# Output projection of layer 1 moved into the program of attention 1, and one wait of TensorE dropped ahead of output projection 0

**Trace summary.** One profiled execution on the slowest core, in us unless ns is written; L12 is line 12 of the kernel. 1 busy time (PEld: TensorE's weight loads), 2 busy tenths in 40 slices (PEclk: granted clock), 3 DMA queues, 4 the chain that ended last, 5 costly groups with the idle time before them and its releaser, 6 DMA issues. The chain is left out here.

```text
span 1530.0 us, 25722 instructions
## 1 busy us (share of the span) xinstructions
PE 1394.1 (91%) x7427; PEld 1069.0 (70%) x7427; DVE 990.1 (65%) x2233; ACT 660.4 (43%) x1776; POOL 450.8 (29%) x1081
## 2 busy tenths in 40 slices
PE   4789998799999999997898999999999999999979
PEld 4578887688888888886775655565556555655557
DVE  5545554588888888886256676767676767676311
ACT  2223332355555555555013454545445454545400
POOL 2231321445544455542011222222222223231100
PEclk9989999899999999999899999999999999999989
DMA  6634330110000100000100002010100010001000
GB/s 180 151 89 120 105 95 0 32 32 17 28 18 15 31 15 30 17 0 16 29 4 16 4 12 59 15 31 16 30 14 30 14 30 14 30 15 42 16 20 21
DMA packets 48612, 55.69 MB, mean 36 GB/s; under 512 B 17704, under 2 KB 43264, under 8 KB 48544
## 3 DMA queue, kind: packets, MB, share of 16 engines
q1 hardware_dynamic: 48544, 54.91, 12.9%
HBM read 53.32 MB, written 1.31 MB: 36 GB/s over the span
## 5 line engine op out<-in xcount | busy, mean ns | idle before, releaser
L1452 DVE TENSOR_REDUCE MN<-PS 128x1 f32<-128x512 f32 (+3 forms) x384 | 209.5, 553 | 138.2 <-PE PS L1236 92.1
L1663 ACT ACTIVATE PT<-PS 128x512 f32<-128x512 f32 (+3 forms) x384 | 185.6, 490 | 256.9 <-PE PS L1219 253.7
L1255 PE MATMUL PS<-PT,V 128*65 128x512 f32 (+3 forms) x768 | 290.4, 487 | 5.0 <-ACT ROWS L1673 2.9
L1217 PE MATMUL PS<-QH,KHL 128*128 128x512 f32 (+3 forms) x384 | 202.8, 528 | 0.0
L1794 POOL TENSOR_SCALAR_AFFINE_SELECT PT<-PT 128x128 f32<-128x128 f32 x256 | 86.5, 345 | 357.6 <-ACT PT L1663 357.0
L1255 PEld LDWEIGHTS PS<-PT,V 128*65 128x65 f32 x768 | 95.1, 139 | 81.1 <-issue 53.0
L1233 PE MATMUL PS<-KHL,QH 128*128 128x512 f32 (+3 forms) x384 | 136.2, 356 | 5.0 <-DVE MN L1452 4.7
L901 ACT ACTIVATE PB<-PS,MX 128x256 f32<-128x256 f32 x128 | 60.9, 476 | 183.2 <-DVE MX L824 183.2
L1219 PE MATMUL PS<-QL,KH 65*128 65x512 f32 (+3 forms) x384 | 133.5, 348 | 0.0
L1782 POOL TENSOR_TENSOR TMP<-RAW,T 128x160 f32<-128x160 f32 x128 | 67.4, 548 | 172.8 <-DVE RAW L1464 107.7
L606 DVE TENSOR_TENSOR BIG<-BIG 128x512 f32<-128x512 f32 x48 | 39.3, 818 | 99.6 <-ACT BIG L575 90.4
(11 more groups left out here) (238 smaller groups left out, 3411.3 us busy)
## 6 DMA issues: line engine op xcount, KB each, us to landing
WR<-in_w SPq DMA_DIRECT2D x24, 384.0 KB, 3.4
ROWS<-reciprocals SPq DMA_DIRECT2D x32, 256.0 KB, 3.4
BIG<-routing_weights SPq DMA_DIRECT2D x16, 384.0 KB, 5.5
BR<-in_b SPq DMA_DIRECT2D x24, 192.0 KB, 3.5
BIG<-routing_weights SPq DMA_DIRECT2D x16, 256.0 KB, 4.8
BIG<-in_gate_t SPq DMA_DIRECT2D x8, 384.0 KB, 5.4
BIG<-in_up_t SPq DMA_DIRECT2D x8, 384.0 KB, 6.0
BIG<-in_down_t SPq DMA_DIRECT2D x8, 384.0 KB, 6.4
```

The source lines that it names most:

```text
L1217: nc.tensor.matmul(bank, KHL[:, p, j * P:(j + 1) * P], QH[:, hh, first:first + w], start=True, stop=False)
L1255: ins = nc.tensor.matmul(PS[0:HD1 + 1, B_O, first - half * 512:512], V1[:, p, j, :], PT[:, at:at + w], start=(j == 0), stop=end)
L1452: v.tensor_reduce(dst, PS[:, B_M + c % 2, 0:w], AX, ALU.max, negate=True).then_inc(m_reduced, 1)
L1663: nc.scalar.activation(PT[:, at:at + w], PS[:, B_ST + c % 3, 0:w], ACT.Exp).then_inc(expd, 1)
```

**Timings so far.**

| what | before |
|---|---|
| time, median of 3 runs (range) | 1531.14 us (1529.59 to 1531.78) |
| the profiled execution: time, span | 1531.76 us, 1530.0 us |
| TensorE (PE) busy | 1394.1 us, 91% |
| VectorE (DVE) busy | 990.1 us, 65% |
| ScalarE (ACT) busy | 660.4 us, 43% |
| GpSimd (POOL) busy | 450.8 us, 29% |
| granted TensorE clock, mean | 0.98 of full speed |

**Computes.**

```python
x = L0_attn_hidden_states
xn = _layernorm(x, axis=-1)
s = _L0_attn_ref(xn, ...)              # ends in: merged @ Wo + bo
g = _silu(_L0_ffn_ref(xn, ...))
x = x + s * g
xn = _layernorm(x, axis=-1)
s = _L1_attn_ref(xn, ...)              # ends in: o @ Wo.T + bo
g = _silu(_L1_ffn_ref(xn, ...))
x = x + s * g
return x
```

**Patch.** Output projection 1 is no longer a block of its own; each engine does its part at the end of the block of attention 1. TensorE does the first 15 pieces of tiles 0 and 1, then waits for the last head's scaling (`o_scaled`), then does piece 16 of both tiles, then the other six tiles in the order of before. The bias is not added by VectorE any more: GpSimd adds bias times gate to `X` beforehand, and VectorE has one operation less per tile (the gate times the sum, then the addition to `X`). The stores are issued in the same block.

In `begin`, TensorE's wait for the rotary tables (`t1_loaded`) is gone. VectorE's is moved from in front of `begin` to in front of the first `rope`; GpSimd keeps its own.

```diff
-        def output(tag, OT, WO, store):
...
-                    for t in range(T):
-                        dve.wait_ge(summed_o, t + 1)
-                        v.tensor_tensor(TMP[:, t % 2, 0:D], PS[:, t % 2, 0:D], BOB[:], ALU.add)\
-                            .then_inc(used_o, 1)
-                        dve.wait_ge(used_o, t + 1)
-                        link(v.tensor_tensor(TMP[:, t % 2, 0:D], TMP[:, t % 2, 0:D], G[:, t, :], ALU.mult))
-                        v.tensor_tensor(X[:, t, :], X[:, t, :], TMP[:, t % 2, 0:D], ALU.add).then_inc(x_new, 1)
...
             def _(sp):
...
-                sp.wait_ge(wo1_loaded, 32)
-                sp.wait_ge(bo1_loaded, 16)
+                for t in range(T):
+                    sp.wait_ge(out_ready, t + 1)
+                    sp.dma_start(dout[t * P:(t + 1) * P, :], X[:, t, :]).then_inc(out_stored, 16)
+                sp.wait_ge(out_stored, 16 * T)
...
             def _(pe):
...
                 def begin():
-                    pe.wait_ge(t1_loaded, 32)
                     for t in range(T):
                         out_tile(t)
...
                 step(G1 - 1, 1)
                 step(G1, 0)
+                pe.wait_ge(wo1_loaded, 32)
+                pe.wait_ge(m_reduced, NC1 * NHEAD)
+
+                def final(t, c):
+                    if c == 0:
+                        ge(pe, out_gated, t - 1)
+                    if c == NPAIR - 1 and t == 0:
+                        pe.wait_ge(o_scaled, NHEAD)
+                    ins = nc.tensor.matmul(PS[:, B_OUT + t % 2, 0:D], OT1[:, c, t * P:(t + 1) * P], WO1[c],
+                                           start=(c == 0), stop=(c == NPAIR - 1))
+                    if c == NPAIR - 1:
+                        ins.then_inc(out_summed, 1)
+                for t in range(2):
+                    for c in range(NPAIR - 1):
+                        final(t, c)
+                for t in range(2):
+                    final(t, NPAIR - 1)
+                for t in range(2, T):
+                    for c in range(NPAIR):
+                        final(t, c)
...
             def _(dve):
...
                     out_tile(6)
+                    dve.wait_ge(t1_loaded, 32)
                     rope(0, 0)
...
-                dve.wait_ge(t1_loaded, 32)
                 begin()
...
                 step(G1 - 1, 1)
                 step(G1, 0)
+                for t in range(T):
+                    dve.wait_ge(out_summed, t + 1)
+                    v.tensor_tensor(TMP[:, t % 2, 0:D], PS[:, B_OUT + t % 2, 0:D], G[:, t, :],
+                                    ALU.mult).then_inc(out_gated, 1)
+                    dve.wait_ge(out_gated, t + 1)
+                    dve.wait_ge(out_based, t + 1)
+                    v.tensor_tensor(X[:, t, :], X[:, t, :], TMP[:, t % 2, 0:D], ALU.add).then_inc(out_ready, 1)
...
             def _(pool):
...
                 step(G1 - 1, 1)
-
-        output("out1", OT1, [WO1A[:, c, :] for c in range(NPAIR // 2)] + [WO1B[:, c, :] for c in range(NPAIR // 2)],
-               True)
+                pool.wait_ge(bo1_loaded, 16)
+                for t in range(T):
+                    y = RAW1[:, t % 2, 0:D]
+                    g_.tensor_tensor(y, BOB[:], G[:, t, :], ALU.mult).then_inc(out_link, 1)
+                    pool.wait_ge(out_link, t + 1)
+                    g_.tensor_tensor(X[:, t, :], X[:, t, :], y, ALU.add).then_inc(out_based, 1)
```

More of the change, by code:

```diff
@@ L1097, in build @@
         bo1_loaded, f1_loaded = sem("bo1_loaded"), sem("f1_loaded")
+        out_summed, out_gated, out_link, out_based, out_ready, out_stored = (
+            sem("out1_summed"), sem("out1_gated"), sem("out1_link"), sem("out1_based"), sem("out1_ready"),
+            sem("out1_stored"))
+        WO1 = [WO1A[:, c, :] for c in range(NPAIR // 2)] + [WO1B[:, c, :] for c in range(NPAIR // 2)]
         n_link, xn_ready, xn_turned, xn_copied = (sem("ln1_link"), sem("ln1_ready"), sem("ln1_turned"),
```

**Effect.** New time over old: 0.9866, so faster.

The changed kernel takes 1510.06 us (median of 4 runs, 1508.77 to 1511.39) against 1530.54 us before (now 4 runs, 1529.59 to 1531.78): ratio 0.9866, 95% interval 0.9849 to 0.9883, 20.5 us less. The profiled execution took 1511.39 us with a span of 1509.7 us.

The account below looks back on a forecast made before the run. The prediction took TensorE to set the pace, standing still once at each of two places. From 1531.14 us it took 9.5 at the start of attention 1 and 11.3 at the end: 1510.3 us, 8 times in 10 between 1507 and 1515.

Parts of the forecast that it names:

- the first gain: Start of the block of attention 1: 7.5 us of wait and 2 us of lower clock go, 9.5 us in all.
- the second: End of the kernel: the idle 9.27 us, the slow 1.55 and one VectorE operation go, 11.3 us in all.
- The wait for the rotary tables: Before output projection 0: without this wait TensorE should begin near 723.6 instead of 731.10, 7.5 us sooner.
- VectorE's wait, moved to the first `rope`: Attention 1: the first rope comes long after the tables have landed, so the moved wait costs nothing.
- The first tile's excess: Output projection 0: its first tile takes 2.2 us over about 6.9, for the lower clock after idling; 2 us go.
- thirty pieces: Start of output projection 1: pieces done ahead of the last head's scaling, lasting 12.9 us, to about 1473.3.
- the idle 9.27 us: Between the last values and output projection 1: TensorE's idle time before the projection starts, all of it to go.
- The clock after the pause (1.55 us): Output projection 1: its first sixteen matmuls take 5.17 against 3.62 us, and this excess goes.
- one VectorE operation (0.46): Tail of the kernel: one VectorE operation of 0.42 us with its gap goes.
- The scaling is back 4 us before it is wanted: End of attention 1: the last head's scaling ends 4 us before the thirty pieces do, covering any slowing by GpSimd.
- The strongest way to slower: Output projection 1: without pauses TensorE is granted the lower clock, up to 55 us more, near 1566 us; slower 0.01.

**Why the prediction was right.**

It gave 1510.3 us for a measured 1510.06, by two separate gains, 9.5 us where the block of attention 1 begins and 11.3 us at the end. The traces show 9.7 and 11.0, at those places. That the total fits to 0.24 us is partly luck: the first gain was put 0.2 us too low and the second 0.3 too high, and the four runs of the changed kernel alone spread over 2.6 us.

The main cause: TensorE, which is busy 91% of the time, lost two long pauses, one in front of each output projection, and with each pause the lower clock after it. The projections begin 7.57 us (counted from the block's first load) and 9.43 us (from the end of the last head's values) sooner and then take 2.14 and 1.20 us less, 20.3 us together; the kernel became 20.5 us faster.

- *The wait for the rotary tables is worth 7.5 us, because the projection does not read them and nothing later waits for the time instead.* Right: the projection begins 0.05 us after the first load instead of 7.62. With that wait alone put back the kernel took 1519.22 us, 9.2 more. VectorE's wait, moved to the first `rope`, cost nothing, as forecast: the sine table was there by 731.44 us, and the first `rope` came at 778.03.
- *The first tile's excess is the lower clock after idling, and 2 us of it go too.* Right: 9.33 us became 7.19. This was an assumption of the prediction and is now shown: with the wait put back but filled with sixteen pieces that nothing reads, the first real tile took 7.21 us at a granted clock of 1.00; with the bare wait, 9.23 us at 0.78. The Trainium skill, page "TensorE: Matmul & The Clock Gate", section "What's actually happening", gives 1.2 GHz for the idle array and 2.4 GHz for the busy one. The trace with the bare wait agrees: the granted clock is 0.50 of full speed late in the pause and as the tile begins, and 1.00 by the tile's end, and the matmuls of that projection take 379 ns in the median and up to 792 ns in the first tile (483 ns in the first tile behind the filled wait).
- *At the end, thirty pieces need 12.9 us, more than the last head's chain of DMAs, so that chain is hidden and the idle 9.27 us go.* Right: TensorE goes on without a pause. With the projection in the same program but begun only after the scaling, the kernel took 1522.35 us, 12.3 more, with 9.39 us of idle time; so merging the programs and moving the bias, without the work done ahead, gains nothing that can be seen.
- *The clock after the pause (1.55 us) and one VectorE operation (0.46) go as well.* The operation is about right: from VectorE's first operation on the last tile to the end it is 0.36 us less than before (3.41 to 3.05), and with the bias put back on VectorE the end of the kernel became 0.49 us longer. The clock is mis-sized: the projection, from its first matmul to VectorE's first operation on the last tile, became 1.20 us shorter (57.01 to 55.81). Its first tile took 8.66 us before, 1.47 over the 7.19 us of a first tile at full clock; some 0.25 us of that is given back, since the two tiles done ahead end back to back, and the third waits until VectorE has emptied the first one's bank (emptied at 1464.84, begun at 1464.90; thirty-two pieces without a wait would have ended at about 1464.65, an estimate). With the 9.43 us by which the projection begins sooner, 1.20 and 0.36 make the 10.99 us of this end.
- *The scaling is back 4 us before it is wanted.* It was back 2.6 us before (1461.17 against about 1463.8), because the DMA that brings the sums took 3.08 us instead of 1.97; what delayed it stays open. GpSimd's operations did not lengthen the scaling itself (1.22 us, as before). The margin was enough: TensorE did not wait for the scaling.
- *The strongest way to slower, the lower clock for a projection without pauses.* It did not come: the granted clock was 1.00 from the end of the last values (1451.00 us) to the last tile (1506.65).

**What to carry to other kernels.**

Look for the pauses of the engine that is busy most of the time, and ask of each whether the work behind it needs all that it waits for: here one wait was for a table that the work does not read, the other for the last sixteenth of what it reads. Both pauses of TensorE cost more here than their length (7.6 us of wait cost 9.7, 9.4 us of wait cost 11.4), so price a long pause together with the tile behind it. When a sum is begun early on parts that are ready, compare the length of those parts with the chain that they cover: two tiles (12.9 us) covered a chain of 9 to 10 us, and one tile (6.5 us, an estimate from the 6.9 us of a whole tile) would not have.

**What the runs showed that was not expected.**

**The clock also varies where the kernel does nothing new.** In the router's stretch of attention 1, some 60 to 80 us behind the first tile, VectorE works through short operations and TensorE waits for it often. Every kernel here has the same program there, yet the granted clock is not the same. The same 20 us in the table by stretch (stretch, length, busy time of PE, PEld, DVE, ACT and POOL with instructions, granted clock, DMA share, GB/s), first of the changed kernel, then of the kernel with the bias on VectorE:

```profile
791.08:811.08 20.00, 16.50 (x66) 11.30 (x67) 14.12 (x50) 5.49 (x10) 5.30 (x8) 0.85 0.00 1
```

```profile
788.78:808.78 20.00, 16.50 (x61) 11.17 (x62) 13.75 (x50) 5.49 (x10) 5.30 (x8) 0.76 0.00 1
```

TensorE got through 66 matmuls in the one and 61 in the other. From the first tile to the first head's reciprocals the two took 135.95 and 138.15 us. Of the six kernels' traces, four show a clock of 0.84 or 0.85 in this stretch and two 0.76, and that way took 135.74 to 138.18 us; why is left open. So 2 us of difference between executions arose where nothing was changed; a change of that size has to be read from its own stretch of the trace.

**Operations of VectorE and GpSimd that read SBUF together hold each other up.** In the changed kernel the scaling took 1.22 us and GpSimd's product beside it 1.80 instead of 0.73. With the wait for the tables put back it also happened the other way round; timeline of that run:

```profile
1466.39 0.73 POOL L1824 TENSOR_TENSOR X<-X,RAW 128x256 f32<-128x256 f32 x1
1466.42 1.78 DVE L1501 TENSOR_TENSOR BIG<-BIG,ROWS 64x1024 f32<-64x1024 f32 x1 [4.85 <-DMA ROWS<-reciprocals]
1467.08 1.71 POOL L1822 TENSOR_TENSOR RAW<-BOB,G 128x256 f32<-128x256 f32 x1
```

GpSimd was first and took its usual 0.73 us, the scaling beside it took 1.78 instead of 1.22, and GpSimd's next operation then took 1.71. The Trainium skill, page "SBUF — State Buffer", section "Who interferes with whom", says that a VectorE instruction with two SBUF inputs contends with a GpSimd instruction that reads SBUF, because its second input comes through a read interface that they share, and that the order of issue decides who blocks. The rows agree: in the changed kernel the scaling, which began 0.01 us earlier, took its usual time, and in this run GpSimd's first operation did. It cost the scaling at most 0.6 us, on a chain with about 2.6 us to spare.
